# Six local attention layers: exponential and its sum head by head on ScalarE, clamps on GpSimd, one swapped read, output copies on VectorE

### What does this kernel compute?

```python
def attn_layer(x, Wqkv, qs, ksc, Wo):
    q, k, v = jnp.split(x @ Wqkv, 3, -1)          # 16 heads of 64, fp32
    q = l2norm(q) * qs
    k = l2norm(k) * ksc
    q = q * cos * scale + rotate_half(q) * sin * scale
    k = k * cos * inv + rotate_half(k) * sin * inv
    # local_attention: windows of 32 queries see 64 keys
    sim = jnp.einsum('bhwie,bhwje->bhwij', bq, bk2) * QK_SCALE     # QK_SCALE = 8
    attn = jax.nn.softmax(jnp.where(mask, -big, sim), -1)
    out = jnp.einsum('bhwij,bhwje->bhwie', attn, bv2)
    return out @ Wo
```

### Which lines change?

The subtraction of the maximum on GpSimd, the one exponential per half, and the separate sum on VectorE become eight exponentials per half on ScalarE, each with the negated maximum as bias and the sum as second output. The clamp of the square sums moves from VectorE to GpSimd; its factor for the queries moves into the rotation tables, which the host computes. The two half-width rotation products become one operation that reads the halves swapped. The copies of the turned output from PSUM move from ScalarE to VectorE. Cut to its core:

```diff
             def exp(n, j):
                 if n not in att:
                     return
-                half = sm[:, HC * j:HC * j + HC, :]
-                after(act, H["scores_shifted"][j], att[n])
-                act.activation(half, half, ACT.Exp).then_inc(H["exp_ready"][j], 1)
+                after(act, H["max_ready"][j], att[n])
+                after(act, H["rden_ready"][j], att[n] - 1)
+                for h in range(HC * j, HC * j + HC):
+                    last = act.activation(sm[:, h, :], sm[:, h, :], ACT.Exp, bias=mx[:, h:h + 1],
+                                          accum_out=den[:, h:h + 1])
+                last.then_inc(H["exp_ready"][j], 1)
...
                 copy_q(n, 0)
-                copy_out(n - 1, 0)
-                copy_out(n - 1, 1)
                 square(n, 1)
...
                 dve.tensor_reduce(ss[:, c, :], sq[:, c, :].rearrange("p (h d) -> p h d", d=DH), AX.X, ALU.add)\
                    .then_inc(C["ss_ready"][c], 1)
-                after(dve, C["ss_ready"][c], i)
-
-                dve.tensor_scalar(ss[:, c, :], ss[:, c, :], 1e-24, QK_SCALE ** -2 if c < QC else 1.0,
-                                  ALU.max, ALU.mult).then_inc(C["ss_clamped"][c], 1)
...
                 dve.tensor_tensor(o1, v, table(first, 0, DH), ALU.mult)
-                dve.tensor_tensor(o2[:, :, 0:half], v[:, :, half:DH], table(first + 1, 0, half), ALU.mult)
-                dve.tensor_tensor(o2[:, :, half:DH], v[:, :, 0:half], table(first + 1, half, DH), ALU.mult)\
-                   .then_inc(C["rot_ready"][c], 1)
+                swapped = bass.AP(bank.tensor, bank.offset + half, [bank.ap[0], [DH, HC], [-half, 2], [1, half]])
+                by_half = rot[layer % 2][:, first + 1, t:t + 1, :].rearrange("p o (s d) -> p o s d", s=2)
+                dve.tensor_tensor(o2.rearrange("p h (s d) -> p h s d", s=2), swapped,
+                                  by_half.to_broadcast([P, HC, 2, half]), ALU.mult).then_inc(C["rot_ready"][c], 1)
...
-                dve.tensor_reduce(mx[:, r], sm[:, r, :], AX.X, ALU.max).then_inc(H["max_ready"][j], 1)
-
-            def denominators(n, j):
+                dve.tensor_reduce(mx[:, r], sm[:, r, :], AX.X, ALU.max, negate=True).then_inc(H["max_ready"][j], 1)
+
+            def invert_denominators(n, j):
...
                 after(dve, H["exp_ready"][j], att[n])
-                dve.tensor_reduce(den[:, r], sm[:, r, :], AX.X, ALU.add).then_inc(H["den_ready"][j], 1)
-                after(dve, H["den_ready"][j], att[n])
                 dve.reciprocal(rden[:, r], den[:, r]).then_inc(H["rden_ready"][j], 1)
...
+            def copy_out(n, j):
+                if n not in att:
+                    return
+                i = turn_of["out", j, n]
+                after(dve, S["turn_ready"], i)
+                after(dve, S["wo_ready"], att[n] - 1)
+                dve.tensor_copy(oT[:, PC * j:PC * j + PC, :], turn_ps[i % 2][:, :].rearrange("p (a b) -> p a b", b=P))\
+                   .then_inc(H["out_copied"][j], 1)
...
             for n in steps:
-                denominators(n - 1, 1)
+                invert_denominators(n - 1, 1)
                 scale_out(n - 1, 1)
                 hidden(n - 2)
+                copy_out(n - 1, 0)
                 add_squares(n, 0)
+                copy_out(n - 1, 1)
                 carry_k(n)
...
                 i = count(n, c)
+                after(pool, C["ss_ready"][c], i)
+                pool.tensor_scalar(ss[:, c, :], ss[:, c, :], 1e-24, None, ALU.max).then_inc(C["ss_clamped"][c], 1)
                 after(pool, C["ss_clamped"][c], i)
...
-            def shift_scores(n, j):
-                if n not in att:
-                    return
-                r = slice(HC * j, HC * j + HC)
-                after(pool, H["max_ready"][j], att[n])
-                pool.tensor_tensor(sm[:, r, :], sm[:, r, :], mx[:, r].unsqueeze(2).to_broadcast([P, HC, KEYS]),
-                                   ALU.subtract).then_inc(H["scores_shifted"][j], 1)
-
...
             for n in steps:
-                shift_scores(n, 0)
                 invert_rest(n)
                 add_rotated(n + 1, 2)
                 add_rotated(n + 1, 0)
                 inverse_std(n - 1)
-                shift_scores(n, 1)
                 prepare_tables(n)
...
-    rows = [np.concatenate([cos * scale, cos * scale], 1), np.concatenate([-sin * scale, sin * scale], 1),
+    by_query = scale * f32(QK_SCALE)
+    rows = [np.concatenate([cos * by_query, cos * by_query], 1), np.concatenate([-sin * by_query, sin * by_query], 1),
             np.concatenate([cos * inv, cos * inv], 1), np.concatenate([-sin * inv, sin * inv], 1)]
```

More of the change, by code:

```diff
@@ L313, in feedforward_stack @@
         H = {name: [sem(f"{name}{j}") for j in range(2)] for name in (
-            "scores_ready", "scores_scaled", "max_ready", "scores_shifted", "exp_ready", "probs_copied", "den_ready",
+            "scores_ready", "scores_scaled", "max_ready", "exp_ready", "probs_copied",
             "rden_ready", "pv_ready", "o_scaled", "out_copied")}
@@ L712, in copy_probs @@
                    .then_inc(H["probs_copied"][j], 1)
-            def copy_out(n, j):
-                if n not in att:
-                    return
-                after(act, S["wo_ready"], att[n] - 1)
-                act.activation(oT[:, PC * j:PC * j + PC, :], turned(("out", j, n)), ACT.Copy)\
-                   .then_inc(H["out_copied"][j], 1)
             def fill_xf(n):
@@ L806, in rotate @@
                     after(dve, S["turn_ready"], turn_of["q", c, attending[i - 1]])
-                v = proj_ps[projection_of[kind, c, n] % 2][:, :].rearrange("p (h d) -> p h d", d=DH)
+                bank = proj_ps[projection_of[kind, c, n] % 2][:, :]
+                v = bank.rearrange("p (h d) -> p h d", d=DH)
                 o1 = t1[:, c, :].rearrange("p (h d) -> p h d", d=DH)
@@ L962, in _ @@
                 normalise(n - 1)
-                denominators(n, 0)
+                invert_denominators(n, 0)
                 rotate(n + 1, 3)
```

### What did one profiled run look like?

One profiled execution on the slowest core, in us unless ns is written; L12 is line 12 of the kernel. 1 busy time (PEld: TensorE's weight loads), 2 busy tenths in 40 slices (PEclk: granted clock), 3 DMA queues, 4 the chain that ended last, 5 costly groups with the idle time before them and its releaser, 6 DMA issues. The chain is left out here.

```text
span 710.7 us, 15996 instructions; the slowest of 8 cores (698.0 to 710.7 us)
## 1 busy us (share of the span) xinstructions
PE 627.1 (88%) x5727; PEld 354.0 (50%) x5727; DVE 536.4 (75%) x1118; ACT 448.0 (63%) x894; POOL 388.4 (55%) x359
## 2 busy tenths in 40 slices
PE   3727999999998987689997899999999999999985
PEld 2402233333332323256665556766666666666664
DVE  5646477787774766798886888889888888998862
ACT  4601366676664664356766767777777777777761
POOL 5500000222020032687885989789788887977840
PEclk9955599999996999999999999999999999999996
DMA  6633122324442220365233452454352464433210
GB/s 132 163 103 104 50 84 84 107 84 136 138 158 85 76 94 20 75 197 126 62 76 128 122 121 60 132 172 117 92 184 62 105 178 109 119 92 85 67 31 11
DMA packets 56614, 73.56 MB, mean 104 GB/s; under 512 B 11604, under 2 KB 37208, under 8 KB 55756
## 3 DMA queue, kind: packets, MB, share of 16 engines
q1 hardware_dynamic: 55184, 71.67, 36.7%
q10 hardware_dynamic: 840, 0.84, 0.4%
q0 software_dynamic: 512, 0.02, 0.0%
HBM read 54.80 MB, written 17.56 MB: 102 GB/s over the span
## 5 line engine op out<-in xcount | busy, mean ns | idle before, releaser
L1806 ACT ACTIVATE probs<-exp_ps 128x448 f32<-128x448 f32 x256 | 128.3, 545 | 106.1 <-PE exp_ps L1742 60.6
L1818 DVE TENSOR_REDUCE maxima<-max_ps 128x1 f32<-128x1024 f32 x112 | 134.7, 1216 | 69.1 <-PE max_ps L1710 41.0
L989 POOL TENSOR_TENSOR rn<-ss,minus_half 128x8 f32<-128x8 f32 x78 | 130.0, 1676 | 23.9 <-DVE ss L790 21.4
L996 POOL TENSOR_TENSOR t<-t 128x512 f32<-128x512 f32 x78 | 99.4, 1275 | 42.5 <-DVE t L817 41.8
L1905 POOL DMA_DIRECT2D qst<-mrow x16 | 8.6, 538 | 192.3 <-DVE mrow L1839 192.3
L1740 PE MATMUL exp_ps<-qst,kst 85*128 85x448 bf16 x256 | 83.4, 382 | 4.5 <-DMA qst<-mrow 3.6
L441 PE MATMUL proj_ps<-wqkv,xs 128*128 128x512 f32 x156 | 81.6, 606 | 2.9 <-DVE t L817 2.1
L1755 PE MATMUL acc_ps<-probs,vst 128*9 128x448 f32 x512 | 65.3, 584 | 3.8 <-ACT probs L1806 3.5
L815 DVE TENSOR_TENSOR t<-proj_ps,rot 128x512 f32<-128x512 f32 x78 | 53.5, 686 | 19.1 <-ACT sq L660 19.0
L1702 PE MATMUL max_ps<-kmx,qmx 32*128 32x512 bf16 (+1 forms) x256 | 49.1, 435 | 16.3 <-DMA band<-lines 12.2
L696 ACT ACTIVATE kT<-turn_ps 64x512 f32<-64x512 f32 x80 | 47.4, 592 | 12.5 <-PE turn_ps L458 9.6
(11 more groups left out here) (210 smaller groups left out, 1230.4 us busy)
## 6 DMA issues: line engine op xcount, KB each, us to landing
vw<-v_rows SPq DMA_DIRECT2D x38, 512.0 KB, 6.5
v_rows<-vals SPq DMA_DIRECT2D x40, 256.0 KB, 2.0
wqkv<-in_L_ffn_Wqkv SPq DMA_DIRECT2D x6, 1536.0 KB, 8.4
band<-lines SPq DMA_DIRECT2D x16, 288.0 KB
kst<-k_rows SPq DMA_DIRECT2D x16, 288.0 KB
ctx_rows<-y SPq DMA_DIRECT2D x14, 224.0 KB
wo_l<-in_L_ffn_Wo SPq DMA_DIRECT2D x6, 512.0 KB, 10.0
k_rows<-parts_k SPq DMA_DIRECT2D x8, 256.0 KB
```

Source lines behind the costliest of these rows:

```text
L989: pool.tensor_tensor(rn[:, c, :], ss[:, c, :], minus_half[:, 0:HC], ALU.pow)\
L996: pool.tensor_tensor(t1[:, c, :], t1[:, c, :], t2[:, c, :], ALU.add).then_inc(C["rot_summed"][c], 1)
L1806: act.activation(probs[step % PROBS][:, :], exp_ps[:, step % RING, 0:FRAME], ACT.Exp)\
L1818: dve.tensor_reduce(maxima[:, h % 2, qt, half:half + 1], max_ps[j % 2][:, :, :], AX.XY, ALU.max)\
```

### What were the times without the change?

| | |
|---|---|
| time, median of 3 runs | 709.17 us (708.02 to 709.98) |
| the profiled execution | 712.5 us, span of its slowest core 710.7 us, all cores 698.0 to 710.7 us |
| busy in the span | PE 627.1 us (88%), DVE 536.4 (75%), ACT 448.0 (63%), POOL 388.4 (55%) |
| busy in the 60 us from 460 to 520 us, within the layers | PE 57.6, DVE 53.0, ACT 45.4, POOL 51.3 |
| granted TensorE clock from 460 to 520 us | 1.00 |

### Did it help?

The edit cost 9.5% of the run time.

The changed kernel took 777.65 us (median of 4 runs, 774.77 to 792.6), against 709.58 us for the kernel before in the same rounds: 1.0949 times as long, 95% interval 1.091 to 1.0988. The 792.6 us run was disturbed on one half of the chip, and the ratio leaves it out. The profiled execution took 777.18 us, its slowest core 775.4 us.

What follows compares the result with a forecast made beforehand. The prediction took a loop through the in-order queues as the bound: 3.6 us a step for longer exponentials, less 0.4 to 0.6 us absorbed, net 3.0 us times 19 is 57 us, giving 766 us; 8 in 10 between 728 and 800 us.

Steps and rivals of the forecast that it cites:

- a loop through the in-order queues: Each token-tile step, about 20 us, 19 attending: a repeating loop through the engines' in-order queues sets the time; no engine is full.
- a stretch in which ScalarE works nearly without a break: In each step, ScalarE runs nearly unbroken from the copy of the attended tile, over copies and squares, to both exponentials.
- The rival forecast: Sums free, VectorE's 2.6 us a step the limit: 1 us a step off, near 690 us; faster by over 0.3%: 0.08.
- The price of an exponential: ScalarE, each half: one exponential of 0.63 us becomes eight of about 0.22 us, 1.8 us without the sum's cost.
- The estimate of 0.05 to 0.15 us for the sum: ScalarE's exponentials: the sum adds 0.05 to 0.15 us each, giving 2.2 to 3.0 us a half, likeliest 2.4.
- The net per step: On the loop: twice 1.8 us more is 3.6 us a step; after absorption by short waits, net 3.0 us.
- What short waits would absorb: Inside ScalarE's nearly unbroken stretch: short waits absorb 0.4 to 0.6 us of the added time.
- VectorE's shorter queue paid back by its two copies: VectorE's shorter queue ahead of the scaled outputs is about paid back by two copies before the next tile's starting sum.
- The saving on VectorE: VectorE, each step: clamps, sums and rotations take off 3.9 us, two output copies return; some 2.6 us less.
- the 0.14 us: VectorE's rotations: each of four a step gets about 0.14 us shorter.

### Why was the prediction right, and which terms were off?

**The main cause.** The softmax's exponential and its sum, taken head by head, lengthened the loop of engine queues that sets the step. Eight exponentials with bias and accumulator hold ScalarE for 2.68 us a half; one over all eight heads held it for 0.64 us. The changed kernel with one exponential per half, GpSimd's subtraction and VectorE's sum put back took 710.48 us, against 708.63 us for the kernel before; the kernel before with the eight exponentials alone took 769.92 us, where the whole change took 777.65. With the eight exponentials kept and only the sum back on VectorE it took 742.42 us, so about half of the loss is the number of operations with their bias and half comes with the accumulator output.

**That a loop through the in-order queues sets the step, and no engine's sum of work.** Right. The prediction had the change act through a stretch in which ScalarE works nearly without a break. VectorE lost 46.4 us of work and GpSimd 21.1 us, and the kernel became 68 us slower. Moving 1.2 us a step of copies back onto ScalarE, the engine with the critical stretch, cost nothing (774.49 us), because they lie where it waits for TensorE. The rival forecast, that VectorE's work was the true limit, the sums cost nothing and the time would end near 690 us, fell: VectorE now waits 2.9 us a step for the values matmuls, and each sum adds 0.094 us.

**The price of an exponential.** The prediction took it from the spacing of three 128-column activations and a slope over the columns. Forecast at 0.22 us for each head without the sum, and 2.2 to 3.0 us a half with it, 2.4 in the likeliest case; measured 0.24 us without and 0.334 us with it, 2.68 us a half. The estimate of 0.05 to 0.15 us for the sum held (0.094 us), but it was made without any row to rest on, so that it held is luck. The Trainium skill, ScalarE: Activation LUTs, section What ACT_TABLE_LOAD costs, gives 280 ns plus 0.833 ns a column for an activation with a bias per row and 93 ns of overlap between neighbours; for 64 columns that is an estimate of 0.24 us. The kernel without the sum on ScalarE agrees with 0.24 us.

**The net per step.** Forecast 3.0 us, measured 3.73 us in a plain step (19.90 to 23.63 us) and 3.7 us in the mean of all steps between the first and the last attended tile (66.3 us over 18). This is the mis-sized term, and with it the 57 us of the forecast against 68 us measured. Of the 0.7 us, 0.56 us are the exponentials (twice 2.68 in place of twice 2.4). What short waits would absorb was put at 0.4 to 0.6 us: 4.08 us more on ScalarE gave 3.73 us a step, so 0.35 us went in all. 0.1 to 0.2 us of it belong to VectorE's lists, told next, so short waits took about 0.2 us, half of what was forecast.

**VectorE's shorter queue paid back by its two copies.** The prediction let what VectorE saves ahead of the scaled outputs and what its copies cost cancel. Nearly right: from ScalarE's copy of the second turned probabilities to its copy of the next attended tile it was 10.17 us before (508.01 to 518.18) and is 10.07 us in the changed kernel (515.75 to 525.82; 10.00 us in most steps). With the two copies back on ScalarE this stretch took 9.51 us (462.25 to 471.76), and a plain step 23.1 to 23.2 us in place of 23.6, so the shorter queue gave about 0.7 us and the copies took about 0.5 us of it. That shows only beside the long exponentials; beside one exponential per half the clamps on GpSimd, the one-operation rotation and the copies together made no difference (710.48 us). The saving on VectorE was put too high: one rotation had taken 1.27 us in the mean with three operations and takes 1.21 us with two, so the 0.14 us was 0.06. The copies cost 0.68 us, not 0.65.

**What the prediction didn't have.** TensorE's clock falls at times: to 0.51 for 2.5 us right after a wait of 2.12 us, at a cost of 1.5 us in that step, and several stretches between 0.76 and 0.96 where the kernel before had 1.00. The slowest core's 18 step lengths sum to 439.9 us, 34.0 us more than with the sum back on VectorE, of which the reads explain 27 us (18 times 1.5). The other 7 us stand in the steps with the lower clock. The falls fit the longer waits: with the sum back on VectorE, TensorE waits 1.36 us in place of 2.12 and keeps 1.00 up to 650 us. That the waits cause them wasn't tried by itself, and they aren't the whole cause: nearly every step of the changed kernel has the wait of 2.12 us, and 13 of 18 keep 1.00. The kernel with the eight exponentials alone has waits of 2.10 us and falls in 8 of 18 steps. What picks the steps stays open.

**What hid a little of the loss.** One step in three also prepares the next layer's tables on GpSimd. It took 21.26 us before and takes 23.96 us now, only 2.7 us more. With one exponential per half, the subtraction back on GpSimd and the sum back on VectorE it took 20.68 us against 20.02 us for a plain step, so part of its former delay of 1.36 us had gone with the other parts of the change; which of them did it was not tried.

### What carries over to other kernels?

Where engines pass work round a loop in fixed order, price a change by the time it adds between two links of the loop, not by the busy time it removes elsewhere; find the loop by the waits that repeat in each step, and check that an engine's idle time lies on the other side of the moved work. Before fusing a reduction into a ScalarE activation, count the operations: here the sum per head took one operation for each head, and eight short operations took four times as long as one over the same 512 columns. That put 4.1 us a step on ScalarE, and all but 0.35 us of it lengthened the step. And a part that costs nothing in one kernel may cost in another: the copies on VectorE showed their 0.5 us a step only once the exponentials were long.

### What did the runs show of the hardware?

- The accumulator output of an activation is a second instruction of 0.19 us, half hidden: it adds 0.094 us to the spacing of 128x64 exponentials (0.24 to 0.334 us).
- Reading swapped halves from PSUM in one VectorE operation of 128x512 takes 0.68 us, no more than an operation that reads them in order (0.68 us); but two half-width operations of 0.41 us overlap, so merging them saved about 0.06 us a rotation (1.27 to 1.21 us).
- The clamp of 128x8 values takes 0.24 us on GpSimd; on VectorE it had taken anything from 0.17 to 1.12 us, 0.49 in the mean.
- Copying 128x512 from PSUM takes 0.68 us on VectorE and 0.60 us on ScalarE.
